# Attention kernel on Trainium2: scores between the two shifted matmuls of even units, whole weighted blocks behind the second, five ring banks for the last units

## The chip, the cores and the metric

One Trainium2 chip, 8 cores. The kernel is one program that every core runs on its own two batch rows of the 16; the cores exchange nothing. The metric is the device time in microseconds of the slowest core. The times shown for the kernel before are the median of 3 runs and the range of them, and beside them one profiled execution.

## What is computed

A block of three residual steps on x of 16 x 512 x 128: half a feed-forward layer with ternary weights, attention with 16 heads of 8 dimensions each, and the same feed-forward layer again.

```python
def _L0_attn_ref(x, wq, bq, wk, bk, wv, bv, wo, bo):
    B, L, D = x.shape                      # 16, 512, 128
    H, Dh = (NUM_HEADS, HEAD_DIM)          # 16, 8
    def proj(w, b):
        return (jnp.einsum('bld,ed->ble', x, w) + b).reshape(B, L, H, Dh).transpose(0, 2, 1, 3)
    q, k, v = (proj(wq, bq), proj(wk, bk), proj(wv, bv))
    scores = jnp.einsum('bhqd,bhkd->bhqk', q, k) * (1.0 / math.sqrt(H))
    attn = jax.nn.softmax(scores, axis=-1)
    out = jnp.einsum('bhqk,bhkd->bhqd', attn, v)
    out = out.transpose(0, 2, 1, 3).reshape(B, L, D)
    return jnp.einsum('bld,ed->ble', out, wo) + bo

x = x + 0.5 * _L0_ffn_ref(_layernorm(x, axis=-1), L0_ffn_W1, L0_ffn_b1, L0_ffn_W2, L0_ffn_b2)
x = x + _L0_attn_ref(_layernorm(x, axis=-1), ...)
x = x + 0.5 * _L0_ffn_ref(_layernorm(x, axis=-1), ...)
```

The feed-forward layer is a 128 to 512 matmul, an exact gelu and a 512 to 128 matmul.

## The kernel before, in words

**Raw engine programs.** Each engine's program is written out by hand, in its own block (SyncE, GpSimd, ScalarE, VectorE, TensorE), and they meet through counting semaphores. What an engine does first is what its program says first; nothing is reordered.

**Units of attention.** A core has two batch rows, A and B, with 16 heads each. Four heads make a group (8 groups, four of A, then four of B), two heads make a pair (`PAIRS` is 2 for each group), and the 512 rows of L make `T` = 4 tiles of 128. A unit u is one tile of one pair: 8 units are one group and 64 units (0 to 63) the whole. The head s = 0 of a pair lies in partitions 0 to 63 and the head s = 1 in 64 to 127, so its matmuls have 64 rows of contraction and the two heads use different halves of the array.

**The steps of a unit.** Three kinds of matmul follow one another through a software pipeline.
- `score(k)` (L716, matmuls on L733): two matmuls of 64x512, one for each head, into one of the two PSUM tiles `s_pair` (each tile is two banks). VectorE's `reduce_scores` (L554) takes the row maxima from it and gives the tile free (`s_used`). The scores are thrown away; only the maxima are kept.
- `turn_max(v)` (L749): once the four units of a pair are reduced, GpSimd splits the maxima (L314, L316), TensorE transposes them, ScalarE copies them out (`max_out`, L428) and a DMA of SyncE (`load_max`, L225) writes them as extra rows of `q_rows`. This is done for pair v at k = 4v + 6.
- `shifted(u, s)` (L752, matmul on L760): the scores once more, transposed and with the maximum subtracted by the extra rows, 64x512, into one bank of the ring `st_bank`. ScalarE's exponential (L420) reads the bank into `probs` and gives it free (`bank_used`). It runs `LEAD` = 9 units behind `score`.
- `weighted(g, kt)` (L763, matmuls on L778): probabilities times values, for the four heads of group g and row tile kt, accumulated over kt in the PSUM bank `shared`. The trace has 8 matmuls for each block.
- `o_out(g)` (L430) copies the finished `shared` to SBUF on ScalarE, `turn_o(g)` (L782, transposes on L786) transposes it, into a free `s_pair` slot, and VectorE's `scale` (L556, on L561 and L563) divides by the sums.

**The ring.** `st_bank` has 3 banks (`ST_BANKS`). Its users in order stand in the list `ring`: the transposed maxima of a pair, and two shifted matmuls of each unit. `ring_free(n)` lets TensorE write place n when place n - 3 has been read by ScalarE. The `s_pair` tiles are handed out in the same manner by the list `taken`, two deep.

**The order on TensorE.** The loop over k (L812 to L841) issues for each k, with u = k - 9: `turn_max` if it is due (always at an odd u), `shifted(u, 0)` and `shifted(u, 1)`, `score(k)`, then, at even u from 6 on, one `weighted` block (`PV_AT`), and once in a group `turn_o`. In the first units (`RAMP`, k below 14) `keep_warm` puts matmuls whose result nobody reads ahead of the scores. For k of 64 to 72 there are no more scores: the drain of the last nine units (55 to 63), in which the attention output of A (`turn_attn` L796, `project_out` L805, matmuls on L803 and L809) and the transposes for A's second feed-forward (`turn`, L605) are placed by step numbers, with a `keep_warm` in most steps. `o_out(g)` stands on ScalarE behind the first exponential of unit 8g + 13.

## Time and profile before

| | us |
|---|---|
| median of 3 runs (range) | 174.06 (173.77 to 180.53) |
| the profiled execution, its own time | 174.47 |
| its span on the slowest core, core 1 | 172.7 |
| spans of all cores | 171.1 to 172.7 |
| busy in it: TensorE matmuls | 150.6 (87%) |
| VectorE | 112.8 (65%) |
| ScalarE | 102.2 (59%) |
| GpSimd | 44.7 (26%) |

All times inside an execution are counted from the start of the span of the core named. Lines are those of the kernel before. A busy matmul row contains the wait in the array's pipeline and can overlap its neighbours, so for TensorE the distance between starts says more than the durations. A row with x4 is four instructions shown as one from the first start to the last end. What stands in square brackets is the idle time of the engine just before and who ended it.

### The profile page before, as it was taken

How to read it: one execution, taken by the hardware profiler on the slowest of the kernel's cores; microseconds unless marked ns; L12 is line 12 of the kernel's file. 1: busy time of each engine (PE TensorE's matmuls, PEld its weight loads, DVE VectorE, ACT ScalarE, POOL GpSimd, SP SyncE). 2: the span in 40 equal slices, each digit the busy share in tenths (PEclk: the TensorE clock that was granted, in tenths of full speed). 3: DMA queues.
4: the chain of work that ended last, by engine and by line, in shares of the span. 5: the costliest groups of instructions: out<-in, count | busy, mean ns of one | idle time of the engine just before them, and what ended most of it. 6: DMA issues, size and time to landing. Idle time of an engine off the chain costs nothing.

```text
span 172.7 us, 2575 instructions; the slowest of 8 cores (171.1 to 172.7 us)
## 1 busy us (share of the span) xinstructions
PE 150.6 (87%) x865; PEld 77.8 (45%) x865; DVE 112.8 (65%) x180; ACT 102.2 (59%) x198; POOL 44.7 (26%) x70
## 2 busy tenths in 40 slices
PE   5268998998999998998998989989989897999792
PEld 5165887653544333333333333332433351358782
DVE  0387474766889987878878878878788242146411
ACT  3112581474657877768768678678687566545150
POOL 8685997761033210000000000000000013000500
PEclk9999999999999999999999999999999999999999
DMA  4910000243022121211210220000000000000011
GB/s 131 221 40 0 0 4 2 55 103 85 2 62 61 38 70 40 63 37 34 61 47 18 64 55 12 0 2 6 0 2 2 0 6 0 2 0 2 4 61 61
DMA packets 4310, 6.26 MB, mean 36 GB/s; under 512 B 1096, under 2 KB 1576, under 8 KB 4296
## 3 DMA queue, kind: packets, MB, share of 16 engines
q1 hardware_dynamic: 4008, 5.56, 12.9%
q10 hardware_dynamic: 288, 0.52, 1.4%
q8 instruction: 7, 0.11, 0.3%
q14 instruction: 7, 0.06, 0.1%
HBM read 1.64 MB, written 0.52 MB: 13 GB/s over the span
## 4 chain that ended last, share of the span: by engine, by line
PE 66%; ACT 11%; DVE 9%; issue 4%; POOL 4%; DMA 4%; ACTq 0%; POOLq 0%
PE shared L778 19%; PE st_bank L760 17%; ACT probs L420 9%; PE s_pair L733 6%; PE s_pair L647 6%; DVE xn L472 4%; DMA res<-in_x 4%; PE st_bank L631 3%; POOL rstd L269 2%; PE s_pair L786 2%; PE st_bank L749 2%; DVE stats L459 2%; PE shared L637 1%; PE st_bank L678 1%; PE shared L641 1%
## 5 line engine op out<-in xcount | busy, mean ns | idle before, releaser
L554 DVE TENSOR_REDUCE row_max<-s_pair 128x2 f32<-128x1024 f32 x64 | 77.3, 1226 | 16.7 <-PE s_pair L733 16.3
L420 ACT ACTIVATE probs<-st_bank 128x512 f32<-128x512 f32 x128 | 67.4, 603 | 20.7 <-PE st_bank L760 20.5
L760 PE MATMUL st_bank<-q_rows,k_rows 64*128 64x512 f32 x128 | 42.0, 469 | 7.1 <-ACT probs L420 7.1
L778 PE MATMUL shared<-probs,v_aug 128*32 128x512 f32 x256 | 34.1, 604 | 1.3 <-issue 1.3
L733 PE MATMUL s_pair<-k_rows,q_rows 64*128 64x512 f32 x128 | 35.0, 436 | 0.0
L760 PEld LDWEIGHTS st_bank<-q_rows,k_rows 64*128 64x128 f32 x128 | 16.7, 183 | 30.0 <-ACT probs L420 23.1
L314 POOL CAST m_stage<-row_max 128x8 fp32r<-128x8 f32 x16 | 3.0, 189 | 84.0 <-DVE row_max L554 84.0
L733 PEld LDWEIGHTS s_pair<-k_rows,q_rows 64*128 64x128 f32 x128 | 14.6, 185 | 5.0 <-issue 5.0
L631 PE MATMUL st_bank<-w_t,h 128*128 128x128 f32 x128 | 15.7, 277 | 0.2
L631 PEld LDWEIGHTS st_bank<-w_t,h 128*128 128x128 f32 x128 | 14.9, 192 | 1.5 <-ACT h L352 1.0
L647 PE MATMUL s_pair<-x_hi,w_t 128*128 128x512 f32 x37 | 15.0, 470 | 0.3 <-DVE row_max L554 0.3
L352 ACT ACTIVATE h<-s_pair,const 128x512 f32<-128x512 f32 x16 | 9.7, 689 | 7.3 <-PE s_pair L619 7.3
L269 POOL TENSOR_TENSOR rstd<-var_eps,minus_half 128x4 f32<-128x4 f32 x6 | 6.2, 1025 | 26.4 <-DVE var_eps L466 26.3
L472 DVE TENSOR_SCALAR xn<-res,mean_var,rstd 128x128 f32<-128x128 f32 x20 | 7.8, 526 | 4.9 <-POOL rstd L269 4.9
L778 PEld LDWEIGHTS shared<-probs,v_aug 128*32 128x32 f32 x256 | 5.1, 107 | 12.0 <-ACT probs L420 7.0
L647 PEld LDWEIGHTS s_pair<-x_hi,w_t 128*128 128x128 f32 x37 | 6.1, 188 | 8.7 <-issue 7.1
L459 DVE BATCH_NORM_STATS2 stats<-res 128x6 f32<-128x128 f32 x24 | 5.2, 280 | 7.3 <-DMA res<-in_x 7.1
L428 ACT ACTIVATE m_turned<-st_bank 16x128 f32<-16x128 f32 x16 | 4.3, 266 | 8.7 <-PE st_bank L749 8.7
L488 DVE SCALAR_TENSOR_TENSOR res<-st_bank,res 128x512 f32<-128x512 f32 x4 | 2.7, 686 | 6.5 <-PE st_bank L631 6.5
L561 DVE RECIPROCAL inv_sum<-s_pair 128x16 f32<-128x16 f32 x7 | 1.8, 257 | 7.9 <-PE s_pair L786 7.9
L653 PE MATMUL shared<-ones 128*128 128x128 f32 x20 | 5.0, 436 | 1.9 <-POOL ident L265 1.9
L614 PE MATMUL s_pair<-x_hi,w_t 128*128 128x512 f32 x16 | 5.6, 479 | 0.8 <-ACT x_hi L347 0.8
(104 smaller groups left out, 140.2 us busy)
## 6 DMA issues: line engine op xcount, KB each, us to landing
q_rows<-q_parts SPq DMA_DIRECT2D x28, 64.0 KB, 2.0
k_rows<-k_parts SPq DMA_DIRECT2D x28, 64.0 KB, 2.0
h<-in_w ACTq DMA_DIRECT2D x2, 256.0 KB, 7.4
res<-in_x SPq DMA_DIRECT2D x2, 256.0 KB, 7.1
out<-res SPq DMA_DIRECT2D x2, 256.0 KB, 2.1
const<-in_consts SPq DMA_DIRECT2D x1, 451.5 KB, 8.9
q_rows<-m_turned SPq DMA_DIRECT2D x16, 8.0 KB
probs<-in_select SPq DMA_DIRECT2D x1, 128.0 KB, 8.7
```

The lines of the kernel that those rows point to most:

```text
L269: e.tensor_tensor(rstd[:, b, :], var_eps[:, b, :], minus_half[:, :], ALU.pow).then_inc(norm[b].step, 1)
L352: e.activation(h[:, b, f, :], h_bank(f), ACT.Gelu, bias=b1_c[:, f:f + 1]).then_inc(ffn[b].h_ready, 1)
L420: e.activation(probs[:, v % PROB_SLOTS, kt, s, :], ring_bank(n)[:, :], ACT.Exp, scale=SCALE)\
L459: i = e.bn_stats(stats[:, b, j, :], res[:, b, j, :])
L472: i = e.tensor_scalar(xn[:, b, j, :], res[:, b, j, :], mean_var[:, b, j, 0:1], rstd[:, b, j:j + 1], ALU.subtract, ALU.mult)
L554: e.tensor_reduce(row_max[:, v % 2, :, t], score_bank(n)[:, :, :], AX.X, ALU.max).then_inc(s_used, 1)
L614: e.matmul(h_bank(f), w1_t[:, f * P:(f + 1) * P], x_hi[:, b, :], start=True, stop=False)
L631: i = e.matmul(bank[:, j * D:(j + 1) * D], h[:, b, f, j * P:(j + 1) * P], w2_t[:, f, :], start=(f == 0 and j == 0), stop=(f == FT - 1), sk ...
L647: e.matmul(bank, w1_t[:, 0:P], x_hi[:, B, :], start=True, stop=True)
L733: i = e.matmul(score_bank(n)[:, s, :], q_rows[rows, g, hh, t * P:(t + 1) * P], k_rows[rows, g, hh, :], start=True, stop=True)
L760: e.matmul(ring_bank(n)[:, :], k_rows[rows, g, hh, kt * P:(kt + 1) * P], q_rows[rows, g, hh, :], start=True, stop=True).then_inc(bank_fill ...
L778: i = e.matmul(shared[VW * n:VW * n + VW, :], v_aug[:, b, kt, GROUP * c + n, :], probs[:, slot, kt, s, :], start=(kt == 0), stop=(kt == T ...
```

## The change

**Even units.** For an even u at or above 0 the loop now issues `shifted(u, 0)`, then `score(k)` with its two heads in reverse order (s = 1 first), then `shifted(u, 1)`, and then, as before, the weighted block. Odd units keep the order. **`o_out`** moves on ScalarE: for groups 0 to 5 from behind the first exponential of unit 8g + 13 to behind the second one of unit 8g + 12, and for group 6 to behind the second exponential of unit 58. **The drain** is written out by hand. The last maxima (pair 15) leave the ring: they are transposed into `s_pair[0]` and copied out by VectorE in place of ScalarE, and SyncE's last `load_max` waits for that copy. From unit 55 on the ring has five banks, the three `st_bank` and the two of `s_pair[1]`; the first use of the latter waits until all scores are reduced. Weighted blocks, transposes and the output projection of A stand between the two shifted matmuls of units, and group 7's weighted blocks, before behind units 61, 62 and 63 and behind `turn`, now stand in units 62 and 63, behind 63 and behind `turn`. The `keep_warm` matmuls of the drain (seven) are gone; the last four ahead of `ffn_out(A, second)` stay.

```diff
-PV_AT, O_OUT, TURN_O = (6, 8, 10, 12), 13, 14
-LAST_PV_AT = (5, 6, 7)
-WARM_UP, RAMP, TAIL = (6, 4), (4, 1, 1, 1, 1, 1, 1, 2, 2, 2, 2, 2, 2, 2), (1, 2, 4)
+PV_AT, O_OUT, TURN_O = (6, 8, 10, 12), 12, 14
+WARM_UP, RAMP, TAIL = (6, 4), (4, 1, 1, 1, 1, 1, 1, 2, 2, 2, 2, 2, 2, 2), 4
...
+        drain = place["scores", UNITS - LEAD, 0]
+        drain_banks = [st_bank[(drain + n) % ST_BANKS] for n in range(ST_BANKS)] + [s_pair[1][:, s, :] for s in range(2)]
         def ring_bank(n):
-            return st_bank[n % ST_BANKS]
+            return st_bank[n % ST_BANKS] if n < drain else drain_banks[(n - drain) % len(drain_banks)]
...
-                if s == 0 and u >= O_OUT and (u - O_OUT) % UNITS_OF_GROUP == 0:
-                    o_out((u - O_OUT) // UNITS_OF_GROUP)
+                g, rest = divmod(u - O_OUT, UNITS_OF_GROUP)
+                if s == 1 and rest == 0 and 0 <= g < GROUPS - 2:
+                    o_out(g)
+                elif s == 1 and u == UNITS - 6:
+                    o_out(GROUPS - 2)
...
+            e.wait_ge(last_max_turned, 1)
+            e.wait_ge(m_in[LAST_PAIR - 2], M_IN)
+            e.tensor_copy(m_turned[:, LAST_PAIR % 2, :], s_pair[0][0:2 * PARTS * T, 1, 0:P]).then_inc(last_max_out, 1)
...
+                elif n < drain + ST_BANKS:
+                    e.wait_ge(bank_used, n - ST_BANKS + 1)
+                elif n < drain + len(drain_banks):
+                    e.wait_ge(s_used, len(taken))
                 else:
-                    e.wait_ge(bank_used, n - ST_BANKS + 1)
+                    e.wait_ge(bank_used, n - len(drain_banks) + 1)
...
-            for k in range(UNITS + LEAD):
+            for k in range(UNITS):
                 u = k - LEAD
+                ahead = u >= 0 and u % 2 == 0
                 if u >= 0:
                     shifted(u, 0)
+                    if not ahead:
+                        shifted(u, 1)
+                score(k, (1, 0) if ahead else (0, 1))
+                if ahead:
                     shifted(u, 1)
-                if k < UNITS:
-                    score(k)
                 between(k)
...
+            shifted_pair(UNITS - 9)
+            shifted(UNITS - 8, 0)
+            weighted(GROUPS - 2, 1)
+            e.wait_ge(s_used, len(taken))
+            e.wait_ge(m_low, LAST_PAIR + 1)
+            e.transpose(s_pair[0][0:2 * PARTS * T, 1, 0:P], m_stage[:, LAST_PAIR % 2, :].bitcast(F32), ident[:, :])\
+                .then_inc(last_max_turned, 1)
+            shifted(UNITS - 8, 1)
+            shifted(UNITS - 7, 0)
+            turn_attn(A, s_pair[0][:, 0, :])
+            shifted(UNITS - 7, 1)
+            shifted(UNITS - 6, 0)
+            weighted(GROUPS - 2, 2)
+            shifted(UNITS - 6, 1)
+            shifted(UNITS - 5, 0)
+            weighted(GROUPS - 2, 3)
+            shifted(UNITS - 5, 1)
+            e.wait_ge(last_max_out, 1)
+            project_out(A, s_pair[0][:, 1, :])
+            shifted_pair(UNITS - 4)
+            turn_o(GROUPS - 2, s_pair[0][:, 0, :])
+            shifted_pair(UNITS - 3)
+            shifted(UNITS - 2, 0)
+            weighted(GROUPS - 1, 0)
+            shifted(UNITS - 2, 1)
+            shifted(UNITS - 1, 0)
+            weighted(GROUPS - 1, 1)
+            shifted(UNITS - 1, 1)
+            weighted(GROUPS - 1, 2)
+            turn(A, second, s_pair[0][:, 1, :])
+            weighted(GROUPS - 1, 3)
             e.wait_ge(bank_used, len(ring))
             turn_o(GROUPS - 1, st_bank[0])
```

TensorE in the main loop of the kernel before, from an odd unit to the transposed maxima behind the next even one (L760 is a shifted matmul, L733 the scores, L778 a weighted block, L749 the maxima):

```order
L760 MATMUL st_bank2<-q_rows,k_rows 128x512
L760 MATMUL st_bank0<-q_rows,k_rows 128x512
L733 MATMUL s_pair1<-k_rows,q_rows 128x512 x2
L760 MATMUL st_bank1<-q_rows,k_rows 128x512
L760 MATMUL st_bank2<-q_rows,k_rows 128x512
L733 MATMUL s_pair0<-k_rows,q_rows 128x512 x2
L778 MATMUL shared<-probs,v_aug 32x512 x4
L749 MATMUL st_bank0<-ident,m_stage 16x128
```

The same place in the changed kernel (L777, L746, L796 and L766 are the same four):

```order
L777 MATMUL st_bank2<-q_rows,k_rows 128x512
L777 MATMUL st_bank0<-q_rows,k_rows 128x512
L746 MATMUL s_pair1<-k_rows,q_rows 128x512 x2
L777 MATMUL st_bank1<-q_rows,k_rows 128x512
L746 MATMUL s_pair0<-k_rows,q_rows 128x512 x2
L777 MATMUL st_bank2<-q_rows,k_rows 128x512
L796 MATMUL shared<-probs,v_aug 32x512 x4
L766 MATMUL st_bank0<-ident,m_stage 16x128
```

The second shifted matmul of the even unit has moved behind the scores and stands directly ahead of the weighted block.

TensorE in the ramp before, units 0 and the start of 1 (L647 is `keep_warm`):

```order
L760 MATMUL st_bank1<-q_rows,k_rows 128x512
L760 MATMUL st_bank2<-q_rows,k_rows 128x512
L647 MATMUL s_pair1<-x_hi,w1_t 128x512 x2
L733 MATMUL s_pair1<-k_rows,q_rows 128x512 x2
L749 MATMUL st_bank0<-ident,m_stage 16x128
```

And now (L660 is `keep_warm`):

```order
L777 MATMUL st_bank1<-q_rows,k_rows 128x512
L660 MATMUL s_pair1<-x_hi,w1_t 128x512 x2
L746 MATMUL s_pair1<-k_rows,q_rows 128x512 x2
L777 MATMUL st_bank2<-q_rows,k_rows 128x512
L766 MATMUL st_bank0<-ident,m_stage 16x128
```

The two shifted matmuls of unit 0 are apart: `keep_warm` and the scores stand between them.

TensorE at the start of the drain before, from the shifted matmuls of unit 55 on (L803 and L809 are A's output, L749 the last maxima):

```order
L760 MATMUL st_bank2<-q_rows,k_rows 128x512
L760 MATMUL st_bank0<-q_rows,k_rows 128x512
L760 MATMUL st_bank1<-q_rows,k_rows 128x512
L760 MATMUL st_bank2<-q_rows,k_rows 128x512
L778 MATMUL shared<-probs,v_aug 32x512 x4
L803 MATMUL s_pair0<-ident,attn 128x128 x4
L749 MATMUL st_bank0<-ident,m_stage 16x128
L760 MATMUL st_bank1<-q_rows,k_rows 128x512
L760 MATMUL st_bank2<-q_rows,k_rows 128x512
L809 MATMUL s_pair0<-const,x_t 128x128 x4
L760 MATMUL st_bank0<-q_rows,k_rows 128x512
L760 MATMUL st_bank1<-q_rows,k_rows 128x512
```

And now (L863 is the transpose of the last maxima, L823 the transpose of A's attention):

```order
L777 MATMUL st_bank2<-q_rows,k_rows 128x512
L777 MATMUL st_bank0<-q_rows,k_rows 128x512
L777 MATMUL st_bank1<-q_rows,k_rows 128x512
L796 MATMUL shared<-probs,v_aug 32x512 x4
L863 MATMUL s_pair0<-ident,m_stage 16x128
L777 MATMUL s_pair1<-q_rows,k_rows 128x512 x2
L823 MATMUL s_pair0<-ident,attn 128x128 x4
L777 MATMUL st_bank2<-q_rows,k_rows 128x512
L777 MATMUL st_bank0<-q_rows,k_rows 128x512
L796 MATMUL shared<-probs,v_aug 32x512 x4
L777 MATMUL st_bank1<-q_rows,k_rows 128x512
L777 MATMUL s_pair1<-q_rows,k_rows 128x512
```

Each weighted block and the transpose of A's attention now stand between the two shifted matmuls of a unit, the banks of `s_pair1` serve as ring, the projection has moved two units later, and no `keep_warm` is left there.

## Rows read from the trace of the kernel before

**Rows 1.** Busy time by engine in the steady loop and the drain: us (count), clock, DMA.

```profile
57.00:134.00 77.00, 70.62 (x431) 26.43 (x431) 62.96 (x60) 57.12 (x117) 6.10 (x26) 1.00 0.13 31
134.00:153.60 19.60, 17.43 (x104) 6.71 (x104) 6.41 (x21) 12.40 (x23) 2.51 (x4) 1.00 0.01 2
```

**Rows 2.** Chain of waits, two transposes of a group's output, one group apart.

```profile
70.52 0.59 PE s_pair L786 x4
...
83.12 0.59 PE s_pair L786 x4
```

**Rows 3.** Timeline of a pair of units: start, us, engine, line, tiles, count, idle before.

```profile
95.63 0.66 PE L786 MATMUL s_pair<-ident,o_sb 128*128 128x128 f32 x4
...
96.21 0.50 PE L760 MATMUL st_bank<-q_rows,k_rows 64*128 64x512 f32 x2
...
96.32 0.19 PEld L733 LDWEIGHTS s_pair<-k_rows,q_rows 64*128 64x128 f32 x2
...
96.55 0.39 PE L733 MATMUL s_pair<-k_rows,q_rows 64*128 64x512 f32 x2
...
96.78 0.39 PE L760 MATMUL st_bank<-q_rows,k_rows 64*128 64x512 f32 x1
96.81 2.06 ACT L420 ACTIVATE probs<-st_bank 128x512 f32<-128x512 f32 x4 [0.93 <-PE st_bank L760]
97.05 2.39 DVE L554 TENSOR_REDUCE row_max<-s_pair 128x2 f32<-128x1024 f32 x2
...
97.46 0.49 PE L760 MATMUL st_bank<-q_rows,k_rows 64*128 64x512 f32 x1 [0.28 <-ACT probs L420]
...
98.11 1.06 PE L778 MATMUL shared<-probs,v_aug 128*32 128x512 f32 x8
...
99.11 0.28 PE L749 MATMUL st_bank<-ident,m_stage 128*16 128x128 f32 x1
...
99.32 0.50 PE L760 MATMUL st_bank<-q_rows,k_rows 64*128 64x512 f32 x2
```

**Rows 4.** Timeline of the ramp, one step of TensorE.

```profile
52.52 0.50 PE L733 MATMUL s_pair<-k_rows,q_rows 64*128 64x512 f32 x2
...
52.86 0.40 PE L760 MATMUL st_bank<-q_rows,k_rows 64*128 64x512 f32 x2
...
53.19 0.73 PE L647 MATMUL s_pair<-x_hi,w_t 128*128 128x512 f32 x2
```

**Rows 5.** Timeline of the drain.

```profile
134.01 0.73 PE L760 MATMUL st_bank<-q_rows,k_rows 64*128 64x512 f32 x3
...
138.12 1.16 PE L809 MATMUL s_pair<-const,x_t 128*128 128x128 f32 x8 [0.24 <-DVE x_t L571]
...
139.21 0.50 PE L760 MATMUL st_bank<-q_rows,k_rows 64*128 64x512 f32 x2
...
139.64 1.07 PE L778 MATMUL shared<-probs,v_aug 128*32 128x512 f32 x8
...
142.67 1.12 DVE L472 TENSOR_SCALAR xn<-res,mean_var,rstd 128x128 f32<-128x128 f32 x4 [1.13 <-POOL rstd L269]
...
145.93 1.06 PE L778 MATMUL shared<-probs,v_aug 128*32 128x512 f32 x8 [1.27 <-issue]
...
151.67 1.06 PE L778 MATMUL shared<-probs,v_aug 128*32 128x512 f32 x8
...
153.55 0.63 PE L786 MATMUL st_bank<-ident,o_sb 128*128 128x128 f32 x4
```

**Rows 6.** Windows, core 4: busy time by engine, clock (last but two) after idle stretches.

```profile
12.50:14.60 2.10, 2.04 (x5) 1.69 (x6) 2.06 (x6) 0.00 (x0) 1.41 (x2) 0.50 0.00 0
```

**Rows 7.** Timeline, core 4, TensorE: the same four matmuls early and later.

```profile
12.56 2.04 PE L614 MATMUL s_pair<-x_hi,w_t 128*128 128x512 f32 x4 [0.78 <-ACT x_hi L347]
...
20.30 1.20 PE L614 MATMUL s_pair<-x_hi,w_t 128*128 128x512 f32 x4
```

**Rows 8.** DMA issues: out<-in, queue, count, KB each, median us from issue to landing.

```profile
q_rows<-q_parts SPq DMA_DIRECT2D x28, 64.0 KB, 2.0
```

More of the change, by code:

```diff
@@ L46, in build @@
     MAX_ROWS = slice(TERMS, P, K_ROWS // PARTS)
+    LAST_PAIR = GROUPS * PAIRS - 1
     A, B = 0, 1
@@ L167, in build @@
             v, ago = divmod(k - TURN, UNITS_OF_PAIR)
-            if ago == 0 and 0 <= v < GROUPS * PAIRS:
+            if ago == 0 and 0 <= v < LAST_PAIR:
                 ring.append(("max", v))
@@ L223, in load_max @@
                 g, hh = divmod(v, PAIRS)
-                e.wait_ge(bank_used, place["max", v] + 1)
+                if v < LAST_PAIR:
+                    e.wait_ge(bank_used, place["max", v] + 1)
+                else:
+                    e.wait_ge(last_max_out, 1)
                 e.dma_start(q_rows[MAX_ROWS, g, hh, :].bitcast(F32).rearrange("r (j l) -> r j l", l=P),
@@ L714, in between, with score @@
                     project_v(B, shared)
-            def score(u):
+            def score(u, halves=(0, 1)):
                 v, g, hh, t = pair_of(u)
@@ L730, in score @@
                     keep_warm(RAMP[u], score_bank(n)[:, 0, :])
-                for s in range(2):
+                for s in halves:
                     rows = slice(64 * s, 64 * s + K_ROWS)
@@ L761, in shifted, with weighted @@
                          start=True, stop=True).then_inc(bank_filled, 1)
-            def weighted(g, kt):
+            def weighted(g, kt, half=0, halves=1):
                 b, c = divmod(g, NG)
@@ L773, in weighted @@
                 e.wait_ge(bank_used, place["scores", UNITS_OF_GROUP * g + UNITS_OF_PAIR + kt, 1] + 1)
+                cols = slice(half * L // halves, (half + 1) * L // halves)
                 for hh in range(PAIRS):
@@ L777, in weighted @@
                         n = PAIRS * hh + s
-                        i = e.matmul(shared[VW * n:VW * n + VW, :], v_aug[:, b, kt, GROUP * c + n, :],
-                                     probs[:, slot, kt, s, :], start=(kt == 0), stop=(kt == T - 1))
-                i.then_inc(pv_done, 1)
+                        i = e.matmul(shared[VW * n:VW * n + VW, cols], v_aug[:, b, kt, GROUP * c + n, :],
+                                     probs[:, slot, kt, s, cols], start=(kt == 0 and half == 0), stop=(kt == T - 1),
+                                     skip_group_check=True)
+                if half == halves - 1:
+                    i.then_inc(pv_done, 1)
             def turn_o(g, bank):
@@ L810, in project_out @@
                 i.then_inc(att[b].op_ps, 1)
-            for k in range(UNITS + LEAD):
+            for k in range(UNITS):
                 u = k - LEAD
                 v, ago = divmod(k - TURN, UNITS_OF_PAIR)
-                if ("max", v) in place and ago == 0:
+                ahead = u >= 0 and u % 2 == 0
+                if ago == 0 and v >= 0:
                     turn_max(v)
@@ L824, in _ @@
                 for n, step in enumerate(PV_AT):
-                    if 0 <= g < GROUPS - 1 and step == at + PV_AT[0]:
+                    if g >= 0 and at + PV_AT[0] == step:
                         weighted(g, n)
-                if u - UNITS_OF_GROUP * (GROUPS - 1) in LAST_PV_AT:
-                    weighted(GROUPS - 1, LAST_PV_AT.index(u - UNITS_OF_GROUP * (GROUPS - 1)))
                 g, rest = divmod(u - TURN_O, UNITS_OF_GROUP)
                 if g >= 0 and rest == 0:
-                    if g < GROUPS - 2:
-                        turn_o_between(g)
-                    else:
-                        turn_o(g, s_pair[1][:, 1, :])
@@ L835, in _ @@
-                if k == UNITS + 1:
-                    e.wait_ge(s_used, len(taken))
-                    turn_attn(A, s_pair[0][:, 0, :])
-                elif k == UNITS + 2:
-                    project_out(A, s_pair[0][:, 1, :])
-                elif k > UNITS + 2 and u != UNITS_OF_GROUP * (GROUPS - 2) + TURN_O:
-                    keep_warm(TAIL[0], s_pair[1][:, 0, :])
-            turn(A, second, s_pair[1][:, 0, :])
-            weighted(GROUPS - 1, T - 1)
-            keep_warm(TAIL[1], s_pair[0][:, 0, :])
+                    turn_o_between(g)
@@ new lines, in shifted_pair @@
+            def shifted_pair(u):
+                shifted(u, 0)
+                shifted(u, 1)
+            shifted_pair(UNITS - 9)
[7 more added lines that the diff above has]
+            shifted(UNITS - 7, 0)
@@ L851, in _ @@
             project_out(B, st_bank[2])
-            keep_warm(TAIL[2], shared[:, :])
+            keep_warm(TAIL, shared[:, :])
             ffn_out(A, second, st_bank[0], range(FT - 1))
```

8 lines of the change are left out of this document (5 added, 3 removed).

## The prediction

> **What bounds the kernel now.** I read the windows first. In the steady loop (57 to 134 us of core 1's span) TensorE is busy 70.6 of 77 us, VectorE 63.0, ScalarE 57.1; in the drain (134.0 to 153.6) TensorE 17.4 of 19.6 and the others at most 12.4 [rows 1]. That looks like a full TensorE, but its busy time contains the array's latency, so I went on to the chain of waits and the timeline. The chain has a period of one group, 8 units: 83.12 - 70.52 = 12.60 us [rows 2]. The timeline shows one pair of units, an odd one and the even one behind it, from 96.21 on [rows 3]: shifted matmuls of the odd unit at 96.21, its scores at 96.55 (0.34 later), the even unit's first shifted matmul at 96.78 (0.23 later). Then TensorE issues nothing until 97.46: the even unit's second shifted matmul needs the ring bank that the exponential of 96.81 reads. The two scores come out behind it, and the weighted block starts at 98.11 and takes until 99.11. So the pair's length is a chain: shifted to exponential 0.60, exponential and release 0.65, second shifted matmul to weighted block 0.65, weighted block 1.00, sum 2.90. Four such pairs, two transposes of maxima at 99.32 - 99.11 = 0.21 and the output transpose at 96.21 - 95.63 = 0.58 give 12.60 us, the period of [rows 2] within 0.01. No engine is full: TensorE waits 0.28 us by the bracket, and really longer, since the matmul issued at 96.78 occupies one half of the array for some 0.23.
>
> **The loop.** The change puts the scores into that wait. In the chain the piece from the second shifted matmul to the weighted block shrinks. Before it is 98.11 - 97.46 = 0.65, with two scores in it. With nothing between, the trace has it in the drain: shifted matmuls at 139.21, weighted block at 139.64, 0.43 [rows 5]. Gain 0.22 us for each pair that has a weighted block. These are the even u from 6 to 54, 25 pairs: 5.5 us.
>
> Does something else become late? Count in the pair from its start at 0 [rows 3]. *TensorE itself:* the scores now follow the even unit's first shifted matmul at 0.57 (96.78 - 96.21) in two slots of 0.23 on alternate halves of the array, free at about 1.03 to 1.14; the release is at 1.25 as before. So 0.1 to 0.2 us of cover is left. *VectorE:* the two reductions run from 0.84 to 3.23 (97.05, 2.39 long). The even unit's scores in the next pair want the bank of the second one at 2.68 + 0.57 = 3.25, so they start on time or 0.05 late, and anything under 0.15 is hidden by the wait for the exponential. *ScalarE:* four exponentials take 2.06 of 2.68; it stays idle. The second shifted result of the even unit is there at 1.25 + 0.60 = 1.85, and ScalarE would not have begun with it before 0.60 + 3 x 0.47 = 2.01 (four in 2.06, the last 0.65 with its release). *The moved o_out:* a copy of the same 128x512 as an exponential, so at most 0.65. It waits for the weighted block (ends about 2.75), and stands ahead of the copy of the maxima and the first exponential of the next pair, which heads the chain. It starts at about 2.8, frees ScalarE at about 3.3, the maxima follow, and that exponential starts some 0.07 late. Bounds from 0 (it fits) to 0.47 (its whole step is late). I take 0.07, for 6 groups 0.4 us; the upper end would be 2.8. In exchange it leaves the place between two exponentials where it costs nothing now. *The maxima's DMA:* from transpose to first use there were 3.11 + 0.57 = 3.7 us, now 2.89 + 0.57 = 3.5. The copy is out after some 0.7, and a larger load of the same queue lands 2.0 after its issue [rows 8], 2.8 in all. SyncE's loads behind it keep their order.
>
> **The ramp.** For u = 0, 2 and 4 there is no weighted block, but `keep_warm` is due between the shifted matmuls and the scores. In [rows 4] scores, shifted matmuls and `keep_warm` follow at 0.33 us each, so TensorE sets the pace there. Both shifted matmuls now run at 0.33 together; apart, they need one slot of 0.23 more on their half of the array (96.55 to 96.78 in [rows 3]). 3 x 0.23 = 0.7 us lost; bounds 0 (if it hides beside the next unit's) and 3 x 0.33 = 1.0.
>
> **The drain.** Here I add up TensorE's new order from the start of unit 55's shifted matmuls to the last `turn_o`, with steps from rows: one or two shifted matmuls (on two halves) to what follows 0.43; three 0.66 (0.34 + 0.23 and the 0.09 by which 0.43 is above 0.34); a weighted block 1.00; four transposes of 128 columns, `turn` too, 0.58; the projection 1.09 (138.12 to 139.21) [rows 3, 5]. The sequence is 0.66 + 1.00, maxima 0.21, 0.43, attention transpose 0.58, 0.43 + 1.00 + 0.43 + 1.00 + 0.43, projection 1.09, 0.43, transpose 0.58, three shifted matmuls 0.66, 1.00, 0.43, 1.00, 0.43, 1.00, `turn` 0.58, and from the last weighted block to the last `turn_o` 153.55 - 151.67 = 1.88. Sum 15.25 us. Now the waits. A five-bank ring asks for the exponential five places back. The tightest is the weighted block of group 7: it needs the second exponential of unit 60, whose shifted matmuls stand at 7.3; with 0.60 to start, 0.47 to the second and 0.65 to release it is 9.0, where TensorE arrives at 8.9. A's normalised rows: from projection to the end of xn the trace has 143.79 - 138.12 = 5.7 [rows 5], so 6.2 + 5.7 = 11.9, wanted at 12.9. The last maxima: transposed at 1.9, copied by VectorE (not in the trace; at most a reduction's 1.2 for a 64 times larger tile), landed 2.0 later [rows 8], so there at 5.1, wanted at 7.3. So the drain is TensorE's own work, 15.3 us with 0.1 for the wait. Before it is 153.55 - 134.01 = 19.5 us, from the start of unit 55's matmuls [rows 5]. The gain of 4.2 has its sources in the trace: five `keep_warm` steps, of 0.43 each if they go like a shifted matmul of as many columns, (the other two stand in the wait for the last o_out) are 2.2, the wait of 1.27 at 145.93 is one more [rows 5], the rest are waits for exponentials. Bounds: nothing if ScalarE's order undoes it, and 5 if also the last o_out comes sooner. I take 4.2. From the last `turn_o` on nothing is changed.
>
> **Sum.** -5.5 + 0.4 + 0.7 - 4.2 = -8.6 us. The profiled execution took 174.47 us, 1.8 more than its span of 172.7, and 0.4 more than the median of 174.06. So 165.9 for such an execution, 165.5 for the median.
>
> **Weights on a half that is in use.** The score weights are loaded at 96.32, within the shifted matmuls of 96.21 on the same halves, and the next matmul on a half starts 0.23 after the one before [rows 3]: loading is hidden. The Trainium skill (TensorE: Matmul & The Clock Gate, Part 3, "What overlaps and what doesn't") says that a weight load overlaps running matmuls only when its row group differs; the row contradicts it, at least as far as issue times tell. What it would make of this kernel is rival 2, priced from rows.
>
> **Rivals.**
> 1. *The reductions take over in the loop.* The scores now stand ahead of the second shifted matmul in TensorE's queue, so what they wait for (VectorE's reduction two back) holds up the chain. If VectorE's idle 0.5 us of a pair (2.90 less 2.39) is in truth needed, the pair stays at 2.90 and only drain and ramp count: 174.06 + 0.7 - 4.2 = 170.6. For it: the margin is 0.15. Against it: the idle time before the reductions ends with the scores, which come no later. Chance 0.09.
> 2. *Weights are not hidden in the new order.* Two steps on one half at 0.23 + 0.19 put the even unit's second shifted matmul at 0.57 + 0.84 = 1.41 in place of 1.25, so a pair gains 0.06 and not 0.22: 165.5 + 25 x 0.16 = 169.5. The load of 0.19 under a running matmul [rows 3] speaks against it. Chance 0.05.
> 3. *The drain gains little,* because a bank of the ring or o_out of group 6, now waiting on ScalarE for a weighted block while exponentials queue behind it, is late where TensorE stands: 165.5 + 4.2 = 169.7 with nothing gained. The count above leaves 0.1 to 1 us of margin at each place. Chance 0.05.
> 4. *Slower: TensorE loses its clock in the drain.* The change removes every `keep_warm` there. On core 4 the granted clock was 0.50 (the level of 1.2 GHz) from 12.5 to 14.6, behind stretches with TensorE mostly idle, and the same four matmuls took 2.04 there against 1.20 later at full clock [rows 6, 7]. The factor is 1.7. Of the drain about 15 us and of the rest about 10 us are TensorE's; at the lower clock throughout they cost 25 x 0.7 = 17.5 more: 183. It decides against the change once the lower clock holds over some 12 us of that work. Against it: by the sum TensorE has no gap above 0.1 us in the drain, and its clock stood at 1.00 with gaps of 1.27 [rows 1, 5]. Chance 0.03.
>
> That the change doesn't do what it says is no rival for the order, which the listing shows; whether the wait was filled is rival 1.
>
> **How the numbers follow.** The forecast, 165.5, has 0.78, and its own range is 163.5 to 168: 25 pairs by 0.05 either way is 1.3, the drain by 1.5, o_out up to 2.5 more. I widen it to 163.0 to 169.5, which takes in rival 2 and leaves out most of 1, 3 and 4. Faster by over 2%, about what a measurement of this kernel can tell from no change, means below 170.6: the forecast, rivals 2 and 3 and half of rival 1, 0.92, which I lower to 0.91 for what I have not thought of; within 2% 0.05; slower 0.04.
>
> **What would show it.** In the changed profile a pair of units in the loop should last 2.68 (2.89 with a transpose of maxima), the group 11.7 to 11.8, with the weighted block 0.43 behind the even unit's second shifted matmul and the scores 0.23 behind its first. The wait for exponentials on the shifted matmuls should remain, near 0.2 us. If the scores wait for reductions and the pair is near 2.9, rival 1 holds; if the second shifted matmul issues at 1.4 with no wait, rival 2. The drain from unit 55 to the last `turn_o` should take 15.3 us; a stretch of ScalarE idle behind o_out with TensorE idle too would be rival 3, a granted clock under 1.00 after the loop rival 4. The ramp to the first weighted block should be 0.7 longer; if it is not, that term was wrong. The forecast as a whole fails if the group is above 12.2 or the drain above 17.

## The result and the profile after

The changed kernel takes 165.01 us, the median of 4 runs (164.9 to 165.56), against 174.06 for the kernel before (three runs, 173.77 to 174.23): a ratio of 0.949, 95% interval 0.946 to 0.952. A fourth run of the kernel before, of 180.53 us, fell into a slower state of the chip and is left out. The forecast was 165.5.

The slowest core went from a span of 172.7 to 163.3 us, 9.4 less. Some 0.7 us of that is not the change, but the lag of the one core that was slowest in the execution of before: its loop ran 1.5 us behind that of core 0 (a weighted block at 82.12 and at 80.61 in their chains of waits), with the same steps. The views of the cores give the medians of each die, first before, then after:

```profile
die 0 (median of its cores): 171.4 us, clock 0.999
die 1 (median of its cores): 171.4 us, clock 0.999
```

```profile
die 0 (median of its cores): 162.6 us, clock 1.000
die 1 (median of its cores): 162.7 us, clock 0.989
```

So 171.4 to 162.6 or 162.7, some 8.7 us. The chain of waits of the changed kernel shows the group in the loop, as in [rows 2]:

```profile
104.96 0.59 PE s_pair L806 x4
...
116.61 0.59 PE s_pair L806 x4
```

11.65 us for 8 units, where it was 12.60. The timeline shows a pair of units and the start of the next one, to be set beside [rows 3]; columns are start, length, engine, line, what it does (L777 shifted matmul, L746 scores, L796 weighted block, L766 the maxima, L442 `o_out`):

```profile
87.69 0.50 PE L777 MATMUL st_bank<-q_rows,k_rows 64*128 64x512 f32 x2
...
88.02 0.40 PE L746 MATMUL s_pair<-k_rows,q_rows 64*128 64x512 f32 x2
...
88.25 0.39 PE L777 MATMUL st_bank<-q_rows,k_rows 64*128 64x512 f32 x1
...
88.28 2.06 ACT L427 ACTIVATE probs<-st_bank 128x512 f32<-128x512 f32 x4 [0.60 <-PE st_bank L777]
...
88.52 2.36 DVE L564 TENSOR_REDUCE row_max<-s_pair 128x2 f32<-128x1024 f32 x2 [0.37 <-PE s_pair L746]
...
88.93 0.49 PE L777 MATMUL st_bank<-q_rows,k_rows 64*128 64x512 f32 x1
...
89.35 1.06 PE L796 MATMUL shared<-probs,v_aug 128*32 128x512 f32 x8
...
90.35 0.28 PE L766 MATMUL st_bank<-ident,m_stage 128*16 128x128 f32 x1
90.48 0.60 ACT L442 ACTIVATE o_sb<-shared 128x512 f32<-128x512 f32 x1
...
90.55 0.50 PE L777 MATMUL st_bank<-q_rows,k_rows 64*128 64x512 f32 x2
...
90.98 0.25 ACT L435 ACTIVATE m_turned<-st_bank 16x128 f32<-16x128 f32 x1
91.15 2.07 ACT L427 ACTIVATE probs<-st_bank 128x512 f32<-128x512 f32 x4
```

The chain is shorter just where it was meant to be. From the second shifted matmul of the even unit (88.93) to the weighted block (89.35) it is 0.42, where [rows 3] have 0.65; the exponentials begin 0.59 after the pair, and the second shifted matmul comes 1.24 after it, as before. The pair lasts 2.66. At 90.48 `o_out` starts in ScalarE's idle time, and the exponential that heads the next chain stands at 91.15, 0.60 behind its matmul of 90.55: the copy delays it by nothing.

The ramp went the other way. On the core of before, from the scores of k = 8 to the first weighted block:

```profile
48.15 0.50 PE L733 MATMUL s_pair<-k_rows,q_rows 64*128 64x512 f32 x2
...
57.64 1.07 PE L778 MATMUL shared<-probs,v_aug 128*32 128x512 f32 x8
```

9.49 us. And after, with what happens between:

```profile
47.35 0.50 PE L746 MATMUL s_pair<-k_rows,q_rows 64*128 64x512 f32 x2
...
49.01 0.39 PE L777 MATMUL st_bank<-q_rows,k_rows 64*128 64x512 f32 x1
...
49.44 0.60 ACT L427 ACTIVATE probs<-st_bank 128x512 f32<-128x512 f32 x1 [0.72 <-PE st_bank L777]
...
49.54 1.04 PE L777 MATMUL st_bank<-q_rows,k_rows 64*128 64x512 f32 x2
...
50.09 0.18 PEld L777 LDWEIGHTS st_bank<-q_rows,k_rows 64*128 64x128 f32 x1 [0.37 <-ACT probs L427]
...
57.91 1.07 PE L796 MATMUL shared<-probs,v_aug 128*32 128x512 f32 x8
```

10.56 us, 1.07 more. The row 49.54 holds both shifted matmuls of unit 1 in 1.04 us, where such a row is 0.50 elsewhere: the second of them was held until 50.09, when the exponential of 49.44 gave back a bank of the ring. That one started late because its matmul (49.01) now stands behind `keep_warm` and the scores.

The drain, beside [rows 5] (L863 the last maxima, L596 their copy, L829 the projection, L806 the transposes of a group's output):

```profile
128.78 0.73 PE L777 MATMUL st_bank<-q_rows,k_rows 64*128 64x512 f32 x3
...
130.44 0.28 PE L863 MATMUL s_pair<-ident,m_stage 128*16 128x128 f32 x1
...
130.75 0.28 DVE L596 COPY m_turned<-s_pair 16x128 f32<-16x128 f32 x1 [1.28 <-PE s_pair L863]
...
134.93 1.16 PE L829 MATMUL s_pair<-const,x_t 128*128 128x128 f32 x8
...
136.02 0.50 PE L777 MATMUL st_bank<-q_rows,k_rows 64*128 64x512 f32 x2
...
137.84 1.07 PE L796 MATMUL shared<-probs,v_aug 128*32 128x512 f32 x8
...
142.26 1.06 PE L796 MATMUL shared<-probs,v_aug 128*32 128x512 f32 x8
...
144.14 0.63 PE L806 MATMUL st_bank<-ident,o_sb 128*128 128x128 f32 x4 [0.81 <-ACT o_sb L442]
```

From unit 55's matmuls to the last transpose it is 144.14 - 128.78 = 15.36 us, where it was 153.55 - 134.01 = 19.54. What follows takes 19.1 us in both (172.7 - 153.6 and 163.3 - 144.1). Five groups of the loop, from the first transpose of a group's output in it to the last, take 58.29 us after (128.27 - 69.98 in the chain) and 62.98 before (133.50 - 70.52). So the 9.4 us between these two cores are, in order of time: start of the core -0.8 (48.15 and 47.35 for the scores of k = 8), ramp +1.07, first weighted block to first transpose -0.8, five groups -4.7, drain -4.2.

### The profile page after: what moved, and what is told of

Read it like the earlier page. It is cut to its first block, busy times and chain, and to the rows that moved or that the text cites. A ratio compares the mean times of both kernels' runs of the same rounds, so it can differ in the third digit from the quotient of the medians.

```text
span 163.3 us, 2561 instructions; the slowest of 8 cores (162.5 to 163.3 us)
## 1 busy us (share of the span) xinstructions
PE 149.6 (92%) x858; PEld 78.3 (48%) x858; DVE 111.5 (68%) x181; ACT 101.3 (62%) x197; POOL 44.7 (27%) x70
## 4 chain that ended last, share of the span: by engine, by line
PE 72%; DVE 11%; ACT 5%; POOL 4%; DMA 3%; issue 3%; ACTq 0%; POOLq 0%
PE st_bank L777 20%; PE shared L796 19%; PE s_pair L746 9%; PE s_pair L660 5%; DVE xn L482 4%; PE st_bank L644 3%; DMA res<-in_x 3%; ACT probs L427 3%; POOL rstd L276 3%; PE s_pair L806 3%; DVE row_max L564 2%; DVE stats L469 2%; PE st_bank L766 2%; PE shared L650 1%; PE st_bank L691 1%
## 5 line engine op out<-in xcount | busy, mean ns | idle before, releaser
L564 DVE TENSOR_REDUCE row_max<-s_pair 128x2 f32<-128x1024 f32 x64 | 75.8, 1221 | 14.5 <-PE s_pair L746 13.8
L427 ACT ACTIVATE probs<-st_bank 128x512 f32<-128x512 f32 x122 | 63.9, 602 | 17.5 <-PE st_bank L777 17.1
L777 PE MATMUL st_bank<-q_rows,k_rows 64*128 64x512 f32 x122 | 42.8, 471 | 0.5
L796 PE MATMUL shared<-probs,v_aug 128*32 128x512 f32 x256 | 34.1, 604 | 0.1
L746 PE MATMUL s_pair<-k_rows,q_rows 64*128 64x512 f32 x128 | 30.4, 432 | 0.1
L777 PEld LDWEIGHTS st_bank<-q_rows,k_rows 64*128 64x128 f32 x122 | 17.0, 183 | 25.0 <-ACT probs L427 17.6
L746 PEld LDWEIGHTS s_pair<-k_rows,q_rows 64*128 64x128 f32 x128 | 13.6, 184 | 6.8 <-issue 5.0
L660 PE MATMUL s_pair<-x_hi,w_t 128*128 128x512 f32 x30 | 11.7, 467 | 0.3 <-DVE row_max L564 0.3
L796 PEld LDWEIGHTS shared<-probs,v_aug 128*32 128x32 f32 x256 | 5.1, 107 | 8.2 <-issue 4.9
L660 PEld LDWEIGHTS s_pair<-x_hi,w_t 128*128 128x128 f32 x30 | 4.9, 188 | 4.2 <-issue 3.1
L766 PEld LDWEIGHTS st_bank<-ident,m_stage 128*16 128x16 f32 x15 | 1.3, 88 | 10.8 <-ACT probs L427 10.1
L627 PE MATMUL s_pair<-x_hi,w_t 128*128 128x512 f32 x16 | 5.6, 481 | 0.8 <-ACT x_hi L354 0.8
L285 POOL MEMSET q_rows<- 128x2048 f32 (+1 forms) x3 | 6.3, 2088 | 0.0
```

The source lines that it names most:

```text
L285: i = e.memset(rows[:, groups, :, :].bitcast(F32), 0.0)
L427: e.activation(probs[:, v % PROB_SLOTS, kt, s, :], ring_bank(n)[:, :], ACT.Exp, scale=SCALE)\
L564: e.tensor_reduce(row_max[:, v % 2, :, t], score_bank(n)[:, :, :], AX.X, ALU.max).then_inc(s_used, 1)
L660: e.matmul(bank, w1_t[:, 0:P], x_hi[:, B, :], start=True, stop=True)
L746: i = e.matmul(score_bank(n)[:, s, :], q_rows[rows, g, hh, t * P:(t + 1) * P], k_rows[rows, g, hh, :], start=True, stop=True)
L777: e.matmul(ring_bank(n)[:, :], k_rows[rows, g, hh, kt * P:(kt + 1) * P], q_rows[rows, g, hh, :], start=True, stop=True).then_inc(bank_fill ...
```

## The experiments

Ratios are to runs of the kernel before on the same chip, whose medians were 173.7 to 173.9 us. The changed kernel itself was timed only in the runs above, not again beside these. The slowest core sets the time, and its span is up to 1.6 us above the shortest, on a different core from one execution to the next; differences of 0.5 us between kernels are therefore also read from stretches within one core and from the medians of the cores (162.6 and 162.7 for the two dies of the changed kernel).

**The old order in every unit.**

```diff
-                ahead = u >= 0 and u % 2 == 0
+                ahead = False
```

> The changed kernel with the old order in every unit (both shifted matmuls ahead of the scores); the new drain and the new place of o_out stay. Theory (the loop gains 0.24 us in each of 25 pairs, the ramp loses 1.3 us, the drain gains 4.2 us): a group of 12.6 us again, about 174.1 - 4.2 = 169.8 us. Rival (the reductions or something else held the pair, and the gain came from the drain and o_out): 165 to 166 us.

169.53 us, ratio 0.975 (0.973 to 0.977). The group is 12.59 us in its chain of waits (120.39 to 132.98), the drain is as in the changed kernel. The theory said 169.8. The new drain alone, with the moved o_out, is worth 4.4 us.

**The old order for units 0, 2 and 4.**

```diff
-                ahead = u >= 0 and u % 2 == 0
+                ahead = u >= PV_AT[0] and u % 2 == 0
```

> The changed kernel with the old order for the even units 0, 2 and 4 alone. Theory (in the ramp the split costs one slot of 0.23 us for each of three even units, and twice some 0.3 us because the next unit's second shifted matmul waits for an exponential that now starts later): the stretch from the scores of k = 8 to the first weighted block is 1.3 us shorter and the time 163.7 us. Rival 1 (only the three slots count, the rest is hidden): 164.3. Rival 2 (the reductions, which are back to back there, take it all up): 165.0.

164.04 us, ratio 0.943 (0.941 to 0.945), below the changed kernel's interval. The timeline of TensorE, from the scores of k = 8 to the first weighted block:

```profile
47.46 0.50 PE L746 MATMUL s_pair<-k_rows,q_rows 64*128 64x512 f32 x2
...
56.31 0.51 PE L746 MATMUL s_pair<-k_rows,q_rows 64*128 64x512 f32 x2 [0.20 <-DVE row_max L564]
...
56.97 1.06 PE L796 MATMUL shared<-probs,v_aug 128*32 128x512 f32 x8
```

9.51 us, the length of before, 1.05 less than in the changed kernel. So the split in the ramp costs about 1 us: between the 0.7 of the slots alone and the 1.3 with both new waits. Why not all of 1.3 comes back is in the row of 56.31: at unit 6 the scores, now ahead of the second shifted matmul, wait 0.20 for a reduction, since the reductions are back to back there. That is rival 1 of the prediction, at one unit, in the ramp alone.

**The loop's order alone, on the kernel before.**

```diff
+                ahead = k < UNITS and u >= PV_AT[0] and u % 2 == 0
                 if u >= 0:
                     shifted(u, 0)
-                    shifted(u, 1)
+                    if not ahead:
+                        shifted(u, 1)
                 if k < UNITS:
-                    score(k)
+                    score(k, (1, 0) if ahead else (0, 1))
+                if ahead:
+                    shifted(u, 1)
```

> The kernel before with nothing changed but the order in the even units from 6 to 54: second shifted matmul behind the scores. Theory: 25 pairs by 0.24 us, 174.1 - 6.0 = 168.1 us, a group of 11.65 us. Rival (the moved o_out is needed for the loop's gain, since the copy between two exponentials holds up the chain): about 169 to 170 us, a group of about 12.0 us.

169.50 us, ratio 0.975 (0.972 to 0.978). The group is 11.77 us (116.65 to 128.42), and once 11.94. The order alone brings 4.4 us and not the 6.0 of the theory. The number is the rival's, 169 to 170; its length for a group, 12.0, was too high, and the next experiment shows where the wait is, which is not where the rival put it. That this version and the one with the old order in the loop bring 4.4 us each and the whole change some 9 is no simple sum of two halves. In the medians of the cores this one brings some 4.6 (171.2 to 166.6 or 166.8) and the other 4.2 (to 167.0 or 167.1); the moved `o_out` saves another 0.8 once both are there (next experiment), and the split in the ramp takes 1.0 back.

**o_out in its old place.**

```diff
-PV_AT, O_OUT, TURN_O = (6, 8, 10, 12), 12, 14
+PV_AT, O_OUT, TURN_O = (6, 8, 10, 12), 13, 14
...
-                if s == 1 and rest == 0 and 0 <= g < GROUPS - 2:
+                if s == 0 and rest == 0 and 0 <= g < GROUPS - 2:
```

> The changed kernel with o_out of groups 0 to 5 back behind the first exponential of unit 8g + 13. Theory (o_out fits ScalarE's idle time in either place): within 0.3 us of the changed kernel, 165.0 us. Rival (the prediction's term: in the new place it delays the chain by 0.07 us for each of 6 groups): 164.6 us. Rival (the old place delays the second exponential, which the tighter pair now needs): 166 to 168 us.

165.98 us, ratio 0.955 (0.953 to 0.956), 1.0 us above the changed kernel, and 0.8 in the medians of the cores (163.4 and 163.6). None of the three expectations holds; the last one, 166 to 168, nearly has the number, but not the wait. The timeline of the slowest core, in the third stretch between two transposes (93.56 to 105.50 in the chain, 11.94 us):

```profile
103.58 0.59 ACT L442 ACTIVATE o_sb<-shared 128x512 f32<-128x512 f32 x1
...
103.74 0.49 PE L777 MATMUL st_bank<-q_rows,k_rows 64*128 64x512 f32 x1
...
104.43 1.06 PE L796 MATMUL shared<-probs,v_aug 128*32 128x512 f32 x8 [0.20 <-ACT o_sb L442]
```

The weighted block of 104.43 is the first of the next group and writes the bank `shared`, which `o_out` (103.58, 0.59 long) still reads. It issues 0.69 after the second shifted matmul and not 0.42. In the other four stretches of this kind the group takes 11.77 or 11.78 us, 0.12 above the changed kernel, in this one 0.28. In the kernel before the same wait was hidden, as its timeline shows:

```profile
93.82 0.59 ACT L435 ACTIVATE o_sb<-shared 128x512 f32<-128x512 f32 x1
...
94.63 1.06 PE L778 MATMUL shared<-probs,v_aug 128*32 128x512 f32 x8
```

The copy ended at 94.41, and the weighted block came at 94.63 because of the scores ahead of it. The tighter pair uncovers the wait, and the move of `o_out` takes it out again. Why one group, the first of row B, pays 0.16 more stays open; that block waits for one semaphore more, and this was not tried.

**The ring of the drain with three banks.**

```diff
-        drain_banks = [st_bank[(drain + n) % ST_BANKS] for n in range(ST_BANKS)] + [s_pair[1][:, s, :] for s in range(2)]
+        drain_banks = [st_bank[(drain + n) % ST_BANKS] for n in range(ST_BANKS)]
```

> The changed kernel with the three st_bank alone as ring in the drain, in place of five banks; order and everything else stay. Theory (the drain is TensorE's own work and exponentials are only wanted late; by the sum three places are short at units 58, 61 and 62, some 0.2 us each): 165.0 + 0.5 = 165.5 us. Rival (the extra two banks are what makes the new drain quick): most of the 4.2 us goes, 168 to 169 us.

166.05 us, ratio 0.955 (0.952 to 0.958). Within the slowest core the drain is 145.21 - 129.30 = 15.91 us in place of 15.36, so 0.55 longer, as the theory said; the other half microsecond of the time is the later start of that core, whose span is 164.3 where the others have 163.0 to 163.9. The two banks of `s_pair` are worth half a microsecond. The other 3.6 us or so of the drain's gain belong to its order, the seven `keep_warm` taken out and the moved transfers together; no run has the old order of the drain without its `keep_warm`, so how they share it stays open.

**Heads in their order.**

```diff
-                score(k, (1, 0) if ahead else (0, 1))
+                score(k)
```

> The changed kernel with the scores of even units in the order of heads 0, 1 again in place of 1, 0, still between the two shifted matmuls, so that two matmuls in a row use the same half of the array, twice a pair of units. Theory (slots of 0.23 us, weights hidden; TensorE has 0.06 to 0.2 us of cover): within 0.3 us of 165.0. Rival (matmuls start in program order, so a repeated half costs a slot of 0.23 us, of which at most 0.2 are covered): up to 25 x 0.2, 166 to 170 us.

165.50 us, ratio 0.952 (0.949 to 0.954), 0.2 above the expected band. Inside the cores of the profiled execution there is no difference: seven of the eight spans are 162.5 to 163.0, and one is 163.8. A pair of the loop starts at 88.15 and has its weighted block done at 90.81, 2.66 as in the changed kernel. No cost of the order of the heads is seen.

**Scores ahead of both shifted matmuls.**

```diff
-                if u >= 0:
-                    shifted(u, 0)
-                    if not ahead:
-                        shifted(u, 1)
-                score(k, (1, 0) if ahead else (0, 1))
-                if ahead:
-                    shifted(u, 1)
+                if u >= 0 and not ahead:
+                    shifted(u, 0)
+                    shifted(u, 1)
+                score(k)
+                if ahead:
+                    shifted(u, 0)
+                    shifted(u, 1)
```

> The changed kernel with the scores of even units ahead of both shifted matmuls. Theory (what counts is that nothing stands between the second shifted matmul and the weighted block; the wait for the bank is filled as well): the loop as in the changed kernel, and in the ramp the slot lost for the split comes back while the exponentials are late by as much: 164.0 to 165.0 us. Rival (the first shifted matmul is needed early, for ScalarE's third exponential): 2.01 us is when ScalarE comes to it, so a loss only if it is later than 1.4: above 166 us.

166.36 us, ratio 0.957 (0.954 to 0.959). The loop is as expected: a pair from 89.14 to 91.81, 2.67, and ScalarE's four exponentials in 2.06. The ramp is not. There both exponentials of an even unit start late, and the shifted matmuls of the next unit wait for them (idle 0.48 at 50.03, 0.45 at 54.13 and 0.48 at 57.73 in the timeline). From the scores of k = 8 (47.53) to the first weighted block (59.35) it is 11.8 us, 1.3 more than in the changed kernel. I had expected the slot and the wait to cancel, and was wrong.

**Three matmuls more in the drain.**

```diff
             e.wait_ge(last_max_out, 1)
+            keep_warm(3, s_pair[0][:, 1, :])
             project_out(A, s_pair[0][:, 1, :])
```

> The changed kernel with three matmuls of 128x512 whose result nobody reads ahead of the output projection of A, in the drain. Theory (the drain is TensorE's own work without waits): all three are paid, 3 x 0.33 = 1.0 us, 166.0 us. Rival (ScalarE or a chain with VectorE sets the drain's length): less than 0.4 us, 165.0 to 165.4 us.

165.93 us, ratio 0.953 (0.950 to 0.957). The timeline of its slowest profiled core (core 1):

```profile
129.07 0.73 PE L777 MATMUL st_bank<-q_rows,k_rows 64*128 64x512 f32 x3
...
135.22 0.96 PE L660 MATMUL s_pair<-x_hi,w_t 128*128 128x512 f32 x3
...
136.01 1.05 PE L829 MATMUL s_pair<-const,x_t 128*128 128x128 f32 x8
...
137.00 0.49 PE L777 MATMUL st_bank<-q_rows,k_rows 64*128 64x512 f32 x2
...
145.12 0.63 PE L806 MATMUL st_bank<-ident,o_sb 128*128 128x128 f32 x4 [0.81 <-ACT o_sb L442]
```

The three take 136.01 - 135.22 = 0.79 us, and the projection then 0.99 and not 1.09. The drain is 145.12 - 129.07 = 16.05 us, 0.69 longer than 15.36: all of it shows. TensorE's work is the drain's length, and what the expectation had wrong is the price of a matmul: three in a row take 0.79 and not 3 x 0.33.

**Half the keep_warm in the ramp,** on the version with the old order for units 0, 2 and 4.

```diff
-WARM_UP, RAMP, TAIL = (6, 4), (4, 1, 1, 1, 1, 1, 1, 2, 2, 2, 2, 2, 2, 2), 4
+WARM_UP, RAMP, TAIL = (6, 4), (4, 1, 1, 1, 1, 1, 1, 1, 1, 1, 1, 1, 1, 1), 4
```

> The ramp_old_order version (old order for units 0, 2 and 4) with one keep_warm matmul in place of two for k = 7 to 13. Theory (TensorE sets the pace of the ramp at 1.32 us a unit; without one slot of about 0.23 to 0.33 us it is the reductions' pace of some 1.2 us): 7 units by 0.1 to 0.2 us, 1 us less than ramp_old_order, about 163.0 us. Rival (the reductions already set it): 164.0 us. Rival (the clock needs the second matmul): a granted clock under 1.00 around the first weighted blocks and 166 us or more.

163.03 us, ratio 0.938 (0.936 to 0.941): the fastest version, 2 us below the changed kernel. From the scores of k = 8 (47.47) to the first weighted block (56.18) it is 8.71 us in place of 9.51, and the reductions run back to back there, six in 6.96 us from 50.77 on. TensorE had set the pace of the ramp, and now they do. The granted clock is 1.00 on all cores from 40 to 160 us, so the rival of the clock does not hold. In the loop behind it the pair is as quick as in the other versions.

**No keep_warm in the last stage.**

```diff
             project_out(B, st_bank[2])
-            keep_warm(TAIL, shared[:, :])
```

> The changed kernel without the last four keep_warm matmuls (ahead of A's second feed-forward output). Theory (TensorE only fills a wait for the gelu there, and gaps of this length leave the granted clock at 1.00 as elsewhere in the traces): within 0.3 us of 165.0. Rival (prediction's rival 4, the clock falls when TensorE idles): the last 19 us stretch by 3 us or more at a granted clock under 1.00.

165.79 us (164.89 to 165.98), ratio 0.953 (0.951 to 0.955), 0.8 above the changed kernel and outside the expected band. The profiled execution is the fastest of the four, 164.89, and does not show why. Its span is 163.1 where the changed kernel has 163.3, and the granted clock of the slowest core from 144 to 163 us is 1.00 in both. What grows is TensorE's idle time ahead of the next transposes (L618): 1.88 us before they start at 152.54, where the changed kernel has 0.95 before 152.66.

The other three executions have no trace, but the mean clock of each core is on record. Seven of their 24 cores stand at 0.987 to 0.990 with spans of 163.7 to 164.2 us, the slowest core of each execution among them. The cores at 0.995 or more in the same three have 162.5 to 163.1, and once 163.7. In no execution of the other kernels here whose cores are on record does a core stand between 0.984 and 0.995. By an estimate from these numbers, a mean of 0.99 over 164 us is 3.3 us at the lower level of 1.2 GHz. Cores with a mean near 0.966, low ahead of the loop and again behind their last matmul, lose some 0.3 us in the profiled executions, and not 1.2. So the rival seems to hold in part: behind the longer gap the clock of some cores may have fallen, at a cost of some 1.2 us and not 3. Where in the span it fell is not shown.

**The scores of even units issued twice.**

```diff
-                score(k, (1, 0) if ahead else (0, 1))
+                score(k, (1, 0, 1, 0) if ahead and u >= PV_AT[0] else (1, 0) if ahead else (0, 1))
```

> The changed kernel with the two score matmuls of the even units from 6 on issued twice into the same banks (the second pair rewrites the same values), between the two shifted matmuls: one more slot of 0.23 us for TensorE in each of 25 pairs. Theory (the pair's length is set by the exponential's release, and TensorE is ready 0.1 to 0.2 us before it): 0.05 to 0.15 us of the slot shows, 166.2 to 168.8 us. Rival (TensorE itself sets the pair now): all of it shows, 165.0 + 25 x 0.23 = 170.8 us. Rival (TensorE has over 0.23 us of cover): 165.0 us.

165.50 us, ratio 0.953 (0.951 to 0.955). The timeline of TensorE for one pair:

```profile
87.94 0.50 PE L777 MATMUL st_bank<-q_rows,k_rows 64*128 64x512 f32 x2
...
88.52 0.39 PE L777 MATMUL st_bank<-q_rows,k_rows 64*128 64x512 f32 x1
88.76 0.63 PE L746 MATMUL s_pair<-k_rows,q_rows 64*128 64x512 f32 x3
89.19 0.50 PE L777 MATMUL st_bank<-q_rows,k_rows 64*128 64x512 f32 x1
89.62 1.06 PE L796 MATMUL shared<-probs,v_aug 128*32 128x512 f32 x8
90.62 0.28 PE L766 MATMUL st_bank<-ident,m_stage 128*16 128x128 f32 x1
```

There are two score matmuls more between 88.52 and 89.19, and yet the second shifted matmul comes at 1.25 and the weighted block at 1.68 after the pair's start, as before; the pair is 2.68 long and the group 11.68. In the loop the slot of 0.23 is covered: four pairs are 0.02 longer together. At unit 6, still in the ramp, it shows in full: from the scores of k = 8 (47.34) to the first weighted block (58.13) it is 10.79 us, 0.23 more than in the changed kernel. That is half of what the time is above 165.0. The last rival holds and my own band (166.2 to 168.8) does not: TensorE has about 0.23 us to spare in the loop, and the exponential's release sets the pair. The count in the prediction, 0.1 to 0.2, was too careful. A possible reason, not tested, is that the last score occupies one half of the array and the second shifted matmul needs the other.

## Why the prediction was right, and where it was not

**The loop** (forecast -5.5 + 0.4 with o_out, 5.1 less). Measured 5.5 less for 24 pairs (0.8 and 4.7 above), 0.23 for each; the 25th ends at the first weighted block and is counted in the ramp. The mechanism is the one named, that the scores fill TensorE's wait for the exponential, and the piece to the weighted block falls from 0.65 to 0.42. Undoing the order gives the old group back (12.59), doing it alone on the kernel before brings 4.4 us. That the reductions take over (rival 1) is refuted for the loop by the groups of 11.65 us, and seen for 0.20 us at one unit of the ramp.

**The moved o_out** (forecast: costs 0.4, and stood where it cost nothing). The cost is wrong, and the second half is true only of the loop of before. In its new place it costs nothing. In its old place it would have cost 0.8 to 1.0 us of the loop's gain, because the first weighted block of the next group waits for `shared`. I looked at what stands behind the copy on ScalarE and not at who waits for the bank that it empties. The term had the wrong sign: without the move the time is 165.98.

**The ramp** (forecast +0.7, bounds 0 to 1.0). Mis-sized: the stretch is 1.07 us longer, though its last pair should have gained 0.2, and going back to the old order brings 1.0 us. The slot of 0.23 for each even unit is right; missing is the ring. The late second shifted matmul makes a late exponential, and where maxima take a place of the ring, the next unit's second shifted matmul waits for it.

**The drain** (forecast -4.2, 15.3 us). Measured 15.36 us, 4.2 less. That it is TensorE's own work is shown by the three added matmuls, all of whose 0.69 us is paid. The weighted block that was counted as the tightest place, due at 9.0, issued at 137.84 - 128.78 = 9.06. The last maxima's copy, which the trace of before did not have, took 0.28 us, inside the bound of 1.2. With that, rival 3 is refuted. How the 4.2 us divide among `keep_warm` steps and waits, which the prediction put at 2.2, 1.27 and the rest, no run shows.

**Weights and halves** (rival 2). The group of 11.65 us refutes the cost of 0.16 a pair, and the order with a half used twice in a row has the same pair of 2.66. The Trainium skill (TensorE: Matmul & The Clock Gate, Part 3, "What overlaps and what doesn't") has a weight load overlap a running matmul only on another row group; no run here shows such a price.

**The clock** (rival 4). In the changed kernel the granted clock was 1.00 on all eight cores from 44 to 161 us, the drain included, so the rival is refuted for the change as made. The lowest mean of a span was 0.966, on core 4, whose clock was low before 22 us (0.50 from 12 to 16) and again after 161 us; its span of 162.8 is like the others. For the last stage, behind the drain, the fear stays open: with the last four `keep_warm` gone too, seven cores of 24 have a mean of 0.987 to 0.990 and a span some 1.2 us longer.

**The sum.** -8.6 us was forecast and about -8.7 is found in the medians of the cores. The rest of the measured 9.05 lies with the slowest core, which in the profiled execution of before is 1.3 us above the median and in that of after 0.6; for the other runs of before in the result this is not shown. That the sum comes out so well is in part luck, as two errors nearly cancel: the ramp lost 0.4 more than forecast, loop and `o_out` together gained 0.4 more.

## What to carry to other kernels

Where an in-order engine waits for a buffer in the middle of its work, move work that has no waits into that place, and read the gain as the length of what no longer stands between the release and the next link of the chain. Then ask of each transfer out of a shared buffer not only what it delays on its own engine but who wants the buffer next: a copy that was free in a loose loop is not in a tight one. A new order pays only where the wait exists; in the ramp, where TensorE was busy with filler, the same order lost 1 us, and less filler gained 1 more.

## What the runs showed of the hardware that was not expected

Three 128x512 matmuls in a row, ahead of others of full height, cost 0.79 us, which is 0.26 each. Ahead of the scores in the ramp one costs 0.43 (49.80 to 50.23 with half the `keep_warm`) and two 0.66 (49.85 to 50.51 with two), so a further one costs 0.23.

Two matmuls of 64 rows on different halves of the array run beside each other. One more slot of 0.23 us on both halves, ahead of a matmul that waits for a semaphore, did not show in the length of a group (11.68 against 11.65), and showed whole (0.23) at the one unit where TensorE sets the pace.

Four matmuls whose result nobody reads, worth nothing in the profiled execution without them, may be what keeps the clock at its upper level on some cores: without them seven cores of 24 had a mean of 0.987 to 0.990 in three executions that no profile covers, a value that no other kernel here showed. One profile, and that of the fastest execution, is not enough to call a filler useless.
